# Attention in a one-core kernel: ScalarE's order changed and the grid split of a running sum made in every third step only

## The chip, the cores and the metric

The kernel runs on one core of one Trainium2 chip. The metric is the device time in microseconds (us) of one execution. The engines are named as in the profile: PE (TensorE), DVE (VectorE), ACT (ScalarE), POOL (GpSimd) and SP (SyncE, which only issues transfers here).

## The reference, cut to what matters

The model is a binarised convolution, an attention block and a mixture-of-experts block, for 8 sequences of 748 tokens. Only the attention matters for this change. It has 8 heads of width 64, so there are 64 heads in all over the batch, each 748 x 748:

```python
def qrt_damping(x):
    return jnp.sin(C1 * x) * jnp.exp(-(x * x) / PHI) + jnp.cos(C2 * x)

def ttt_filter(scores):
    int_scores = (jnp.abs(scores) * PHI_INT).astype(jnp.int32)     # PHI_INT = 1618
    mod9 = int_scores % 9
    chaos = (mod9 == 0) | (mod9 == 3) | (mod9 == 6)
    return scores * jnp.where(chaos, PHI_INV, 1.0)

scores = jnp.einsum('bhqd,bhkd->bhqk', q, k) / sqrt(64)
attn = jax.nn.softmax(ttt_filter(scores), axis=-1)
attn = attn * qrt_damping(attn)
ctx = jnp.einsum('bhqk,bhkd->bhqd', attn, v)
```

The filter multiplies a score by 0.618 when the integer part of 1618 times its size is divisible by three. The largest scores of a row decide its softmax, and a tiny difference in such a score can flip the filter. The kernel therefore computes the eight largest scores of every row a second time, with sums that imitate the rounding of the reference.

## The kernel before, in words

Four parts run one after the other: `tokens`, `projections`, `attention`, `experts`. The change is in `attention` alone.

**Layout.** A head's 748 query rows are six overlapping tiles of 128 rows (tiles 0 to 2 are half 0, tiles 3 to 5 half 1). `sc` holds the scores, `w1`, `w2` and `wi` are work arrays of the size of all six tiles, with eight extra columns per row for the eight candidates. `kv_c` holds the gathered key and value rows of the candidates (48 blocks of 128 rows, in two buffers that alternate by head).

**Order.** Each engine has its own hand-written `step(n, j, before, ahead)`, and semaphores join them. In step n the engines work on three heads: the exact candidate sums, the filter and the softmax maximum of head n, the damping and the product with v of head n-1, and the plain scores of head n+1. Steps 1 to 60 run in a loop two at a time, and the others are written out.

**DVE, step n.** `scales(n-1, 0)` inverts the softmax sums of a half (it waits for ACT's Exp of that half); `queries`, `grid_products` and `low_products` prepare exact products for half 0 (`grid_products` waits for ACT's `key_grid`); `fractions` masks a half of the turns (waits for ACT's L1019); `largest(n+1, 0)` finds the eight largest scores; `weigh` multiplies sine and Exp (L1229, waits for ACT's Sin) and then makes the weights (L1235 and L1237, waits for the cosine). Then come the products of half 1, `largest(n+1, 1)`, `rounded_steps`, the line L1275 that makes the remainder of the division by three in `w1` (it reads what ACT's L1057 left), `candidate_filter`, `finish(n-1)` (L1243, the head's result out of PSUM), and `filtered` (L1199 and L1203, waits for ACT's Abs L1064; it ends with L1206 once per half, which is what releases ACT's Exp).

**`rounded_steps`.** The sum over 64 products is carried in four lanes, so after a first add (L1145) there are 15 steps. Each step has five operations, each done for two halves of the candidates: `grid` = `acc` rounded to a grid (L1152, a tensor_scalar), `low` = `acc` - `grid` (L1157), `high` = `grid` + next product's main part (L1161), `low` += next small part (L1166), `acc` = `high` + `low` (L1170). Each instruction waits for the one two places earlier.

**ACT, step n.** Score copies of head n+1 out of PSUM, tiles 0 to 3 (L971); `waves(n-1)`: for each half the turns (L1019), the squares (L1022) and an Exp (L1024), then Sin for both halves (L1028) and the cosine (L1033); `key_grid(n, 1)` (L981); score copies of tiles 4 and 5; copies and diagonals for the product with v of half 0; Abs and division of head n (L1055, L1057); the same for half 1; the copies of the turned q and k of head n+2 (L959, L963); the Abs L1064; `key_grid(n+1, 0)`, which waits until the gather of half 0 of head n+1 has landed; then Exp of both halves of head n (L1009).

**PE.** Scores of head n+1 (L886) into two pairs of PSUM banks, so tile t waits until ACT has copied tile t-2; the product with v of head n-1 (L898, L907, L913); the transposes of q and k of head n+2 (L876).

**POOL.** `gather` issues 24 indirect transfers per half of a head (L854). Half h of head n+2 goes into the buffer that head n used, and it waits until all three tiles of that half of head n have been multiplied with v (`pv_ready`).

**SP.** It loads q and k of head n+2 when the exact products of head n are done, loads v when PE has finished head n-1, and stores the result that L1243 left.

Of the kernel before, what the change touches and what calls it, by code (L numbers as in the profile page):

```python
# [13 lines left out]
ALU = mybir.AluOpType  # L14
ACT = mybir.ActivationFunctionType
# [9 lines left out]
DK = 64  # L25
# [649 lines left out]
def attention(nc, s):  # L675
# [13 lines left out]
    TH = TILES // 2  # L689
    PC = TILES * CAND  # L690
    HC = TH * CAND
    SMALL_OPS = 10 * (DK // 4 - 1)
    TURN_GROUPS = 2 * TILES
    assert N % 2 == 0 and N >= 6
    with ExitStack() as ctx:
        def sb(name, shape, dt=F32):
# [23 lines left out]
        lanes = sb("lanes", [P, 4, PC, 4])  # L720
        pair = sb("pair", [P, PC, 2])
        w1 = sb("w1", [P, TILES, W])
        w2 = sb("w2", [P, TILES, W])
# [109 lines left out]
        @block.gpsimd  # L833
        def _(gp):
            gp.memset(ident[:, :], 0.0)  # L835
            gp.memset(biases[:, 0:1], -1.0 / 3.0)
            gp.memset(biases[:, 1:2], math.pi / 2.0)
            gp.memset(biases[:, 2:3], -(0.5 - 2.0 ** -25))
            gp.memset(biases[:, 3:4], -BELOW_PI)
            gp.memset(biases[:, 4:5], CUT_1)  # L840
            gp.memset(base[:, :], 0.0).then_inc(ident_ready, 1)
            gp.wait_ge(ident_ready, 1)
            gp.affine_select(out=ident[:, :], in_=ident[:, :], compare_op=ALU.not_equal, fill=1.0,
                             base=0, pattern=[[-1, P]], channel_multiplier=1).then_inc(ident_ready, 1)
            table = s["kv"].rearrange("b h r d -> (b h r) d")

            def gather(n, j, half, used):
                if used is not None:
                    wait_alone(gp, pv_ready, used, passed)
                wait_alone(gp, rows_ready, n * 2 + half + 1, passed)  # L850
                for i in range(HC):
                    at = half * HC + i
                    rows = row_of[:, at // CAND, at % CAND:at % CAND + 1]
                    gp.indirect_dma_start(kv_c[:, j, at, :], None, table,  # L854
                                          bass.IndirectOffsetOnAxis(rows, 0)).then_inc(gathered[half], 16)

            for n in range(2):
                for half in range(2):
                    gather(n, n, half, None)
            with gp.Fori(0, N // 2 - 1) as two:  # L860
                for j in range(2):
                    for half in range(2):
                        gather(two * 2 + j + 2, j, half, two * (2 * TILES) + (j * TILES + half * TH + TH))

        @block.tensor
        def _(pe):
# [84 lines left out]
        def _(act):  # L951
# [52 lines left out]
            def exponents(m):  # L1004

                for half in range(2):
                    act.wait_ge(max_ready, m * 2 + half + 1)
                    for t in tiles_of(half):
                        last = act.activation(w2[:, t, :], w2[:, t, :], ACT.Exp, bias=stats[:, 1, t:t + 1],  # L1009
                                              accum_out=stats[:, 2, t:t + 1])  # L1010
                    last.then_inc(exp_ready, 1)

            def waves(m):

                for half in range(2):
                    at = span(half)
                    act.wait_ge(inv_ready, m * 2 + half + 1)
                    for t in tiles_of(half):
                        last = act.activation(wi[:, t, :], w2[:, t, :], ACT.Copy, scale=stats[:, 4, t:t + 1])  # L1019
                    last.then_inc(turn_ready, 1)  # L1020
                    for t in tiles_of(half):
                        act.activation(w1[:, t, :], w2[:, t, :], ACT.Square, scale=stats[:, 3, t:t + 1])  # L1022
                    act.drain()
                    act.activation(w1[:, at, :], w1[:, at, :], ACT.Exp, scale=-1.0 / PHI)  # L1024
                for half in range(2):
                    at = span(half)
                    act.wait_ge(frac_ready, m * 2 + half + 1)
                    act.activation(wi[:, at, :].bitcast(F32), wi[:, at, :], ACT.Sin, scale=TURN_STEP,  # L1028
                                   bias=biases[:, 3:4]).then_inc(sin_ready, 1)
                for half in range(2):  # L1030
                    act.wait_ge(sin_used, m * 2 + half + 1)
                    for t in tiles_of(half):
                        last = act.activation(wi[:, t, :].bitcast(F32), w2[:, t, :], ACT.Sin,  # L1033
                                              scale=stats[:, 5, t:t + 1], bias=biases[:, 1:2])
                    last.then_inc(wave_ready, 1)

            def step(n, j, before, ahead):

                if ahead >= 1:
                    scores(n + 1, 1 - j, range(0, TH + 1))  # L1040
                if before:
                    waves(n - 1)
                if ahead < 0:
                    turned_weights(n - 1, 0)
                    turned_weights(n - 1, 1)
                    return
                key_grid(n, j, 1)
                if ahead >= 1:
                    scores(n + 1, 1 - j, range(TH + 1, TILES))
                if before:  # L1050
                    turned_weights(n - 1, 0)
                act.wait_ge(masked, n + 1)
# [17 lines left out]
            turned_qk(0)  # L1070
# [13 lines left out]
        def _(dve):  # L1084
# [51 lines left out]
            acc, grid, low, high = (lanes[:, i, :, :] for i in range(4))  # L1136

            def rounded_steps(n, j):

                def before_last(at):  # L1140
                    if at >= 2:
                        dve.wait_ge(small_ops, n * SMALL_OPS + at - 1)

                small = kv_c[:, j, :, 0:DK]
                dve.tensor_tensor(acc, main[:, :, 0:4], small[:, :, 0:4], ALU.add)  # L1145
                dve.drain()
                for i in range(4, DK, 4):
                    at = 10 * (i // 4 - 1)
                    for half in range(2):
                        c = cands(half)  # L1150
                        before_last(at + half)
                        dve.tensor_scalar(grid[:, c], acc[:, c], M_SCORE, M_SCORE, ALU.add,  # L1152
                                          ALU.subtract).then_inc(small_ops, 1)
                    for half in range(2):
                        c = cands(half)
                        before_last(at + 2 + half)
                        dve.tensor_tensor(low[:, c], acc[:, c], grid[:, c], ALU.subtract).then_inc(small_ops, 1)  # L1157
                    for half in range(2):
                        c = cands(half)
                        before_last(at + 4 + half)  # L1160
                        dve.tensor_tensor(high[:, c], grid[:, c], main[:, c, i:i + 4],  # L1161
                                          ALU.add).then_inc(small_ops, 1)
                    for half in range(2):
                        c = cands(half)
                        before_last(at + 6 + half)
                        dve.tensor_tensor(low[:, c], low[:, c], small[:, c, i:i + 4], ALU.add).then_inc(small_ops, 1)  # L1166
                    for half in range(2):
                        c = cands(half)
                        before_last(at + 8 + half)
                        dve.tensor_tensor(acc[:, c], high[:, c], low[:, c], ALU.add).then_inc(small_ops, 1)  # L1170
                dve.drain()

            def candidate_filter(j):
# [65 lines left out]
            def finish(m):  # L1239
# [3 lines left out]
                dve.tensor_tensor(out[:, :, :], ps[:, 7, 0:TILES * DK].rearrange("p (t d) -> p t d", d=DK),  # L1243
                                  stats[:, 3, :].unsqueeze(2).broadcast_to([P, TILES, DK]),
                                  ALU.mult).then_inc(out_ready, 1)

            def step(n, j, before, ahead):
# [27 lines left out]
                dve.scalar_tensor_tensor(w1[:, :, 0:S], wi[:, :, 0:S], -3.0, w1[:, :, 0:S], ALU.mult,  # L1275
                                         ALU.add).then_inc(rest_ready, 1)
# [352 lines left out]
```

## Time and profile before

| | us |
|---|---|
| median of 3 runs | 12757.14 (12755.49 to 12761.2) |
| the profiled execution, its own time | 12759.28 |
| its span in the profile | 12757.6 |
| attention's `rounded_steps`, first and last start | 5172.0 and 11909.0 |
| DVE busy over the whole span | 10528.1 (83%) |
| ACT busy over the whole span | 8486.6 (67%) |

The span is the stretch from the first to the last instruction that the profiler saw. Times in rows are counted from its start. In rows of a timeline the columns are the start (us), the duration (us), the engine, the line, the operation, what it writes and reads, how many instructions are merged in the row and, in square brackets, how long the engine sat idle before it and what ended that. In rows of waits they are the waiting instruction, what it waited for, the total in us, the number of times and the longest. A row of windows gives the stretch and its length, the busy time (and instructions) of PE, PE's weight loads, DVE, ACT and POOL, then PE's granted clock as a share of 2.4 GHz, the busy share of the DMA engines, and GB/s.

### The profile page before, as it was taken

How to read it: one execution, taken by the hardware profiler on the slowest of the kernel's cores; microseconds unless marked ns; L12 is line 12 of the kernel's file. 1: busy time of each engine (PE TensorE's matmuls, PEld its weight loads, DVE VectorE, ACT ScalarE, POOL GpSimd, SP SyncE). 2: the span in 40 equal slices, each digit the busy share in tenths (PEclk: the TensorE clock that was granted, in tenths of full speed). 3: DMA queues.
4: the chain of work that ended last, by engine and by line, in shares of the span. 5: the costliest groups of instructions: out<-in, count | busy, mean ns of one | idle time of the engine just before them, and what ended most of it. 6: DMA issues, size and time to landing. Idle time of an engine off the chain costs nothing. (4 is left out here: it accounts for less than half of the span.)

```text
span 12757.6 us, 137206 instructions
## 1 busy us (share of the span) xinstructions
PE 9197.1 (72%) x37498; PEld 7484.1 (59%) x37498; DVE 10528.1 (83%) x20352; ACT 8486.6 (67%) x11259; POOL 3888.0 (30%) x3197
## 2 busy tenths in 40 slices
PE   3799999999999999455555555555555555555588
PEld 2578877888778887344444444444444444444455
DVE  5688888888888888888888888888888888888532
ACT  0577777877777776566666666666666666666511
POOL 0000000000000000655555555555555555555310
PEclk7899999999999999555555555555555555555555
DMA  2100000000000000111111111111111111111100
GB/s 71 24 11 11 11 11 9 6 11 11 11 11 11 11 11 12 39 37 37 37 37 38 37 37 37 37 37 37 37 37 37 37 37 38 37 37 37 32 25 8
DMA packets 530647, 347.44 MB, mean 27 GB/s; under 512 B 471796, under 2 KB 472308, under 8 KB 529847
## 3 DMA queue, kind: packets, MB, share of 16 engines
q0 software_dynamic: 104576, 218.88, 6.5%
q1 hardware_dynamic: 425270, 120.39, 4.4%
q14 instruction: 604, 4.94, 0.1%
q8 instruction: 197, 3.23, 0.1%
HBM read 278.64 MB, written 60.31 MB: 27 GB/s over the span
## 5 line engine op out<-in xcount | busy, mean ns | idle before, releaser
L854 POOL DMA_INDIRECT b_kv_c<-kv,b_row_of x3072 | 3809.4, 1240 | 3023.2 <-PE b_ps L913 2065.5
L627 DVE SCALAR_TENSOR_TENSOR p_part<-p_grid,p_ps 128x1024 fp32r<-128x1024 f32 x3276 | 3996.3, 1221 | 603.9 <-ACT p_grid L642 602.7
L642 ACT ACTIVATE p_grid<-p_ps,p_m_col 120x1024 f32<-120x1024 f32 x3276 | 3650.5, 1116 | 1067.8 <-PE p_ps L663 1066.7
L657 PE MATMUL p_ps<-p_table,p_z_high 72*128 72x512 f32 x6656 | 2090.1, 395 | 84.7 <-DMA p_z_low<-z_cut 74.3
L663 PE MATMUL p_ps<-p_part,p_z_low 128*120 128x512 f32 x6552 | 2064.3, 396 | 0.0
L654 PE MATMUL p_ps<-p_part,p_unit 128*128 128x512 f32 x6552 | 2046.7, 393 | 0.0
L886 PE MATMUL b_ps<-b_k_t,b_q_t 64*128 64x374 f32 x1536 | 916.3, 777 | 1287.0 <-ACT b_sc L971 1245.3
L898 PE MATMUL b_ps<-b_ident,b_w 128*124 128x128 f32 (+1 forms) x2304 | 628.0, 423 | 1588.9 <-DVE b_w L1237 1588.9
L657 PEld LDWEIGHTS p_ps<-p_table,p_z_high 72*128 72x128 f32 x6656 | 1258.3, 189 | 378.3 <-issue 90.8
L913 PE MATMUL b_ps<-b_kv_c,b_diag 128*128 128x64 f32 x6144 | 1470.7, 421 | 0.0
L898 PEld LDWEIGHTS b_ps<-b_ident,b_w 128*124 128x124 f32 (+1 forms) x2304 | 491.7, 253 | 1658.3 <-DVE b_w L1237 1658.3
L886 PEld LDWEIGHTS b_ps<-b_k_t,b_q_t 64*128 64x128 f32 x1536 | 453.7, 304 | 1704.7 <-ACT b_sc L971 1298.2
L835 POOL MEMSET b_ident<- 128x128 f32 x1 | 0.2, 204 | 4693.5 <-POOLq L481 4693.5
L654 PEld LDWEIGHTS p_ps<-p_part,p_unit 128*128 128x128 f32 x6552 | 1233.0, 188 | 312.2
L913 PEld LDWEIGHTS b_ps<-b_kv_c,b_diag 128*128 128x128 f32 x6144 | 1403.0, 333 | 0.0
L663 PEld LDWEIGHTS p_ps<-p_part,p_z_low 128*120 128x120 f32 x6552 | 1196.5, 183 | 303.6
L907 PE MATMUL b_ps<-b_v,b_a_t 124*128 124x64 f32 (+1 forms) x4608 | 1095.3, 411 | 191.9 <-ACT b_a_t L990 191.9
L907 PEld LDWEIGHTS b_ps<-b_v,b_a_t 124*128 124x128 f32 (+1 forms) x4608 | 1071.2, 333 | 239.4 <-ACT b_a_t L990 239.4
L1001 ACT ACTIVATE b_diag<-b_ident,b_w 128x128 f32<-128x128 f32 x3072 | 973.7, 393 | 0.0
L1229 DVE TENSOR_TENSOR b_w<-b_w,b_wi 128x2268 f32<-128x2268 f32 x128 | 317.0, 2518 | 250.8 <-ACT b_wi L1028 250.8
L981 ACT ACTIVATE b_k_grid<-b_kv_c,b_biases 128x1536 f32<-128x1536 f32 x128 | 200.9, 1569 | 447.4 <-DMA b_kv_c<-kv,b_row_of 447.4
L990 ACT ACTIVATE b_a_t<-b_ps 124x384 f32<-124x384 f32 x384 | 187.0, 487 | 433.2 <-PE b_ps L898 433.2
(248 smaller groups left out, 12263.5 us busy)
## 6 DMA issues: line engine op xcount, KB each, us to landing
b_kv_c<-kv,b_row_of POOLq DMA_INDIRECT x3072, 2.5
p_z_high<-z_cut SPq DMA_DIRECT2D x832, 3.8 KB
p_z_high<-z_cut SPq DMA_DIRECT2D x832, 1.9 KB
p_z_low<-z_cut SPq DMA_DIRECT2D x832, 15.0 KB
b_k<-kv SPq DMA_DIRECT2D x384, 32.0 KB, 1.7
b_q<-q SPq DMA_DIRECT2D x384, 32.0 KB, 1.7
b_v<-kv SPq DMA_DIRECT2D x384, 32.0 KB
c_heads<-ctx POOLq DMA_DIRECT2D x48, 256.0 KB, 3.5
```

Source lines behind the costliest of these rows:

```text
L627: dve.scalar_tensor_tensor(banked(part[:, x, :]), banked(grid[:, x, :]), M_PROJ, total(x), ALU.subtract, ALU.subtract).then_inc(part_ready ...
L642: act.activation(banked(grid[0:ROWS, x, :]), total(x)[0:ROWS, :, :], ACT.Identity, bias=m_col[0:ROWS, :]).then_inc(grid_ready[x], 1)
L654: pe.matmul(total(x)[:, half, :], unit[:, :], part[:, x, 512 * half:512 * half + 512], start=False, stop=False, skip_group_check=True)
L657: pe.matmul(total(x)[:, half, :], z_high[0:TABLE_ROWS, x, slot, :], table[:, k // CHUNK, 512 * half:512 * half + 512], start=(k == 0), sto ...
L663: mm = pe.matmul(total(x)[0:ROWS, half, :], z_low[:, x, slot, :], moving, start=False, stop=True, skip_group_check=True)
L854: gp.indirect_dma_start(kv_c[:, j, at, :], None, table, bass.IndirectOffsetOnAxis(rows, 0)).then_inc(gathered[half], 16)
L886: mm = pe.matmul(ps[:, 2 * (t % 2) + half, 0:HALF], q_t[:, t, :], k_t[:, HALF * half:HALF * half + HALF], start=True, stop=True)
L898: mm = pe.transpose(ps[0:block_rows(kb), 4 + g % 3, P * i:P * i + P], w2[:, t, STRIDE * kb:STRIDE * kb + block_rows(kb)], ident[:, :])
L907: mm = pe.matmul(ps[:, 7, DK * t:DK * t + DK], a_t[0:block_rows(kb), g % 2, i, :], v[0:block_rows(kb), j, kb, :], start=(kb == 0), stop=False)
L913: mm = pe.matmul(ps[:, 7, DK * t:DK * t + DK], diag[:, part, i, :], kv_c[:, j, t * CAND + c, DK:], start=False, stop=(c == CAND - 1))
L1001: last = act.activation(diag[:, part, i, :], ident[:, :], ACT.Copy, scale=w2[:, t, c:c + 1])
L1229: dve.tensor_tensor(w1[:, at, :], w1[:, at, :], wi[:, at, :].bitcast(F32), ALU.mult).then_inc(sin_used, 1)
```

## The change

- ACT: two score copies of head n+1, then the turns of half 0, one score copy, the turns of half 1, then squares and Exps of both halves, then Sin of both; the fourth score copy now stands between Sin and cosine. The Abs L1064 stands ahead of the q and k copies. `key_grid(n+1, 0)` stands between the Exp of half 0 and the Exp of half 1.
- DVE: the rounding to the grid is done in steps 12, 24, 36, 48 and 60 only. In the other steps `high`, to which the last product was added, is what the grid value was. The remainder line (L1275 before) is issued after step 48 and no longer after the last one. `queries` stands ahead of `scales(n-1, 0)`, and `finish` behind `filtered`, with a drain after it.
- POOL: the gather waits for each tile's product with v by itself, and no longer for all three tiles of a half.

```diff
@@ gpsimd @@
             def gather(n, j, half, used):
-                if used is not None:
-                    wait_alone(gp, pv_ready, used, passed)
                 wait_alone(gp, rows_ready, n * 2 + half + 1, passed)
-                for i in range(HC):
-                    ...
+                for t in tiles_of(half):
+                    if used is not None:
+                        wait_alone(gp, pv_ready, used + (t + 1), passed)
+                    for c in range(CAND):
+                        gp.indirect_dma_start(kv_c[:, j, t * CAND + c, :], None, table,
+                                              bass.IndirectOffsetOnAxis(row_of[:, t, c:c + 1], 0)
+                                              ).then_inc(gathered[half], 16)
@@ scalar, waves @@
                 for half in range(2):
                     at = span(half)
-                    act.wait_ge(inv_ready, m * 2 + half + 1)
-                    for t in tiles_of(half):
-                        last = act.activation(wi[:, t, :], w2[:, t, :], ACT.Copy, scale=stats[:, 4, t:t + 1])
-                    last.then_inc(turn_ready, 1)
                     for t in tiles_of(half):
                         act.activation(w1[:, t, :], w2[:, t, :], ACT.Square, scale=stats[:, 3, t:t + 1])
...
                                    bias=biases[:, 3:4]).then_inc(sin_ready, 1)
+                if ahead >= 1:
+                    scores(m + 2, 1 - j, range(TH, TH + 1))
                 for half in range(2):
                     act.wait_ge(sin_used, m * 2 + half + 1)
@@ scalar, step @@
                 if ahead >= 1:
-                    scores(n + 1, 1 - j, range(0, TH + 1))
+                    scores(n + 1, 1 - j, range(0, 2))
                 if before:
-                    waves(n - 1)
+                    turns(n - 1, 0)
+                if ahead >= 1:
+                    scores(n + 1, 1 - j, range(2, TH))
+                if before:
+                    turns(n - 1, 1)
+                    waves(n - 1, j, ahead)
...
+                act.wait_ge(rest_ready, n + 1)
+                act.activation(w1[:, :, 0:S], w1[:, :, 0:S], ACT.Abs, bias=biases[:, 2:3]).then_inc(dist_ready, 1)
                 if ahead >= 2:
                     turned_qk(n + 2)
-                act.wait_ge(rest_ready, n + 1)
-                act.activation(w1[:, :, 0:S], w1[:, :, 0:S], ACT.Abs, bias=biases[:, 2:3]).then_inc(dist_ready, 1)
+                exponents(n, 0)
                 if ahead >= 1:
                     key_grid(n + 1, 1 - j, 0)
-                exponents(n)
+                exponents(n, 1)
@@ vector, rounded_steps @@
                 for i in range(4, DK, 4):
-                    at = 10 * (i // 4 - 1)
+                    if i % GRID_EVERY == 0:                      # GRID_EVERY = 12
+                        for half in range(2):
+                            ...
+                            dve.tensor_scalar(high[:, c], acc[:, c], M_SCORE, M_SCORE, ALU.add,
+                                              ALU.subtract).then_inc(small_ops, 1)
+                    of = main[:, :, 0:4] if i == 4 else high
                     for half in range(2):
-                        dve.tensor_scalar(grid[:, c], acc[:, c], M_SCORE, M_SCORE, ...)
+                        dve.tensor_tensor(low[:, c], acc[:, c], of[:, c], ALU.subtract).then_inc(small_ops, 1)
...
+                        dve.tensor_tensor(high[:, c], of[:, c], main[:, c, i:i + 4],
+                                          ALU.add).then_inc(small_ops, 1)
...
+                    if i == REST_AT:                             # REST_AT = 48
+                        rests(n)
@@ vector, step @@
+                if ahead >= 0:
+                    queries(j)
                 if before:
                     scales(n - 1, 0)
                 if ahead >= 0:
-                    queries(j)
                     grid_products(n, j, 0)
...
                 rounded_steps(n, j)
-                dve.wait_ge(trunc_ready, n + 1)
-                dve.scalar_tensor_tensor(w1[:, :, 0:S], wi[:, :, 0:S], -3.0, w1[:, :, 0:S], ...)
                 candidate_filter(j)
+                filtered(n, j)
                 if before:
                     finish(n - 1)
-                filtered(n, j)
```

## Rows read from the trace of the kernel before

**Rows 1.** Busy time by engine, granted clock and DMA over the attention stage.
```profile
5172.00:11909.00 6737.00, 3738.70 (x14921) 3197.78 (x14920) 5937.93 (x15403) 4576.23 (x7559) 3745.55 (x3009) 0.51 0.14 37
```

**Rows 2.** The first instruction of `rounded_steps`, one per head: durations, first and last start.
```profile
L1145 DVE TENSOR_TENSOR b_lanes<-b_main,b_kv_c x64: 345/349/360, 5172.0 to 11909.0; 128x192 f32<-128x192 f32 x64
```

**Rows 3.** Waits in the stretch 5300 to 11800 us (61 heads).
```profile
ACT b_k_grid L981 <- DMA b_kv_c<-kv,b_row_of: 378.2, 61, 9.8
...
DVE b_w L1229 <- ACT b_wi L1028: 233.4, 61, 3.8
...
DVE b_stats L1213 <- ACT b_w L1009: 215.7, 61, 7.2
...
DVE b_wi L1221 <- ACT b_wi L1019: 57.4, 61, 1.1
DVE b_w L1199 <- ACT b_w L1064: 51.9, 61, 1.0
```

**Rows 4.** Timeline of DVE, one head of the loop.
```profile
8060.37 0.35 DVE L1145 TENSOR_TENSOR b_lanes<-b_main,b_kv_c 128x192 f32<-128x192 f32 x1
...
8062.64 0.33 DVE L1152 TENSOR_SCALAR b_lanes<-b_lanes 128x96 f32<-128x96 f32 x2
8062.88 0.42 DVE L1157 TENSOR_TENSOR b_lanes<-b_lanes 128x96 f32<-128x96 f32 x2
...
8086.05 4.83 DVE L1275 SCALAR_TENSOR_TENSOR b_w<-b_wi,b_w 128x4488 f32<-128x4488 int32 x1
...
8093.52 0.56 DVE L1243 TENSOR_TENSOR b_out<-b_ps,b_stats 128x384 f32<-128x384 f32 x1
8094.98 2.50 DVE L1199 TENSOR_SCALAR b_w<-b_w 128x4488 f32<-128x4488 f32 x1 [0.91 <-ACT b_w L1064]
...
8100.36 0.17 DVE L1206 TENSOR_SCALAR b_stats<-b_stats 128x3 f32<-128x3 f32 x1
...
8103.20 0.17 DVE L1206 TENSOR_SCALAR b_stats<-b_stats 128x3 f32<-128x3 f32 x1
...
8108.43 1.76 DVE L1119 SCALAR_TENSOR_TENSOR b_kv_c<-b_k_grid,b_kv_c 128x1536 f32<-128x1536 f32 x1 [0.15 <-issue]
...
8134.12 4.95 DVE L1229 TENSOR_TENSOR b_w<-b_w,b_wi 128x2268 f32<-128x2268 f32 x2 [3.83 <-ACT b_wi L1028]
8139.55 2.52 DVE L1235 TENSOR_TENSOR b_w<-b_wi,b_w 128x2268 f32<-128x2268 f32 x1 [0.47 <-ACT b_wi L1033]
```

**Rows 5.** Timeline of ACT, the same head.
```profile
8084.50 1.23 ACT L959 ACTIVATE b_k_t<-b_ps 64x124 f32<-64x124 f32 x6 [4.80 <-PE b_ps L876]
...
8101.14 1.58 ACT L981 ACTIVATE b_k_grid<-b_kv_c,b_biases 128x1536 f32<-128x1536 f32 x1 [6.18 <-DMA b_kv_c<-kv,b_row_of]
...
8104.03 0.93 ACT L1009 ACTIVATE b_w<-b_w,b_stats 128x756 f32<-128x756 f32 x1
...
8109.49 1.45 ACT L971 ACTIVATE b_sc<-b_ps 128x748 f32<-128x748 f32 x2
8113.21 0.79 ACT L971 ACTIVATE b_sc<-b_ps 128x748 f32<-128x748 f32 x1 [2.27 <-PE b_ps L886]
...
8116.40 2.54 ACT L1019 ACTIVATE b_wi<-b_w,b_stats 128x756 int32<-128x756 f32 x3
...
8130.61 1.28 ACT L1028 ACT_TABLE_LOAD   x1
```

**Rows 6.** Timeline of ACT in the first head, where the Exp waits for DVE.
```profile
5206.89 1.28 ACT L1009 ACT_TABLE_LOAD   x1
5211.02 0.93 ACT L1009 ACTIVATE b_w<-b_w,b_stats 128x756 f32<-128x756 f32 x1 [2.85 <-DVE b_stats L1206]
```

**Rows 7.** Timeline of POOL, gathers of the same head.
```profile
8060.27 0.94 POOL L854 DMA_INDIRECT b_kv_c<-kv,b_row_of  x1 [33.36 <-PE b_ps L913]
...
8087.08 4.62 POOL L854 DMA_INDIRECT b_kv_c<-kv,b_row_of  x1 [0.30 <-issue]
```

**Rows 8.** Timeline of PE: the end of the first tile's product with v, one head later.
```profile
8151.05 1.92 PE L913 MATMUL b_ps<-b_kv_c,b_diag 128*128 128x64 f32 x8
```

More of the change, by code:

```diff
@@ L691, in attention @@
     HC = TH * CAND
-    SMALL_OPS = 10 * (DK // 4 - 1)
+    GRID_EVERY = 12
+    SMALL_OPS = 8 * (DK // 4 - 1) + 2 * ((DK - 1) // GRID_EVERY)
     TURN_GROUPS = 2 * TILES
+    REST_AT = 3 * DK // 4
     assert N % 2 == 0 and N >= 6
@@ L719, in attention @@
         main = sb("main", [P, PC, DK])
-        lanes = sb("lanes", [P, 4, PC, 4])
+        lanes = sb("lanes", [P, 3, PC, 4])
         pair = sb("pair", [P, PC, 2])
@@ L862, in _ @@
                     for half in range(2):
-                        gather(two * 2 + j + 2, j, half, two * (2 * TILES) + (j * TILES + half * TH + TH))
+                        gather(two * 2 + j + 2, j, half, two * (2 * TILES) + j * TILES)
         @block.tensor
@@ L1002, in turned_weights, with exponents, turns, waves @@
                     last.then_inc(diag_ready, 1)
-            def exponents(m):
-                for half in range(2):
-                    act.wait_ge(max_ready, m * 2 + half + 1)
-                    for t in tiles_of(half):
[L1009 to L1013, printed above, removed]
+            def exponents(m, half):
+                act.wait_ge(max_ready, m * 2 + half + 1)
+                for t in tiles_of(half):
+                    last = act.activation(w2[:, t, :], w2[:, t, :], ACT.Exp, bias=stats[:, 1, t:t + 1],
+                                          accum_out=stats[:, 2, t:t + 1])
+                last.then_inc(exp_ready, 1)
+            def turns(m, half):
+                act.wait_ge(inv_ready, m * 2 + half + 1)
+                for t in tiles_of(half):
+                    last = act.activation(wi[:, t, :], w2[:, t, :], ACT.Copy, scale=stats[:, 4, t:t + 1])
+                last.then_inc(turn_ready, 1)
+            def waves(m, j, ahead):
                 for half in range(2):
                     at = span(half)
-                    act.wait_ge(inv_ready, m * 2 + half + 1)
-                    for t in tiles_of(half):
-                        last = act.activation(wi[:, t, :], w2[:, t, :], ACT.Copy, scale=stats[:, 4, t:t + 1])
-                    last.then_inc(turn_ready, 1)
                     for t in tiles_of(half):
@@ L1048, in step @@
                 if ahead >= 1:
-                    scores(n + 1, 1 - j, range(TH + 1, TILES))
+                    scores(n + 1, 1 - j, range(TH + 1 if before else TH, TILES))
                 if before:
@@ L1134, in low_products, with rests @@
                 dve.drain()
-            acc, grid, low, high = (lanes[:, i, :, :] for i in range(4))
+            def rests(n):
+                dve.wait_ge(trunc_ready, n + 1)
+                dve.scalar_tensor_tensor(w1[:, :, 0:S], wi[:, :, 0:S], -3.0, w1[:, :, 0:S], ALU.mult,
+                                         ALU.add).then_inc(rest_ready, 1)
+            acc, low, high = (lanes[:, i, :, :] for i in range(3))
             def rounded_steps(n, j):
@@ L1146, in rounded_steps @@
                 dve.drain()
+                at = 0
                 for i in range(4, DK, 4):
-                    at = 10 * (i // 4 - 1)
+                    if i % GRID_EVERY == 0:
+                        for half in range(2):
+                            c = cands(half)
+                            before_last(at + half)
+                            dve.tensor_scalar(high[:, c], acc[:, c], M_SCORE, M_SCORE, ALU.add,
+                                              ALU.subtract).then_inc(small_ops, 1)
+                        at += 2
+                    of = main[:, :, 0:4] if i == 4 else high
                     for half in range(2):
@@ L1160, in rounded_steps @@
                         before_last(at + 4 + half)
-                        dve.tensor_tensor(high[:, c], grid[:, c], main[:, c, i:i + 4],
-                                          ALU.add).then_inc(small_ops, 1)
+                        dve.tensor_tensor(low[:, c], low[:, c], small[:, c, i:i + 4], ALU.add).then_inc(small_ops, 1)
                     for half in range(2):
@@ L1165, in rounded_steps @@
                         before_last(at + 6 + half)
[L1166 to L1169, printed above, removed]
                         dve.tensor_tensor(acc[:, c], high[:, c], low[:, c], ALU.add).then_inc(small_ops, 1)
+                    at += 8
+                    if i == REST_AT:
+                        rests(n)
+                assert at == SMALL_OPS
                 dve.drain()
@@ L1245, in finish @@
                                   ALU.mult).then_inc(out_ready, 1)
+                dve.drain()
             def step(n, j, before, ahead):
+                if ahead >= 0:
+                    queries(j)
                 if before:
```

9 lines of the change are left out of this document (removed).

## The prediction

> **What bounds the kernel now.** I looked first at where attention starts and ends and at the busy times in between. `rounded_steps` starts 64 times between 5172.0 and 11909.0, once per head [rows 2], so 63 gaps take 6737.0 us, 106.9 each, and 107.2 for a head of the loop. In that stretch DVE is busy 5937.9 us (88%), ACT 4576.2 (68%), POOL and PE 56% each [rows 1]. The other three parts of the kernel are untouched. PE's granted clock is 0.51 here, its level of 1.2 GHz [rows 1]; what PE does in this stage is mostly waited for by nobody, so I keep it as it is.
>
> Second, the waits of DVE. It waits for ACT at five places per head: 233.4 us in 61 heads for Sin (3.83 each), 215.7 for Exp (3.54), 57.4 for the turns (0.94), 51.9 for the Abs L1064 (0.85) [rows 3] and 0.47 for the cosine [rows 4]. That is 9.6 us per head. A head's time is therefore DVE's work (about 97.6, with the short gaps between dependent instructions) plus these waits. No gain is to be had elsewhere.
>
> Third, why ACT is late there. `key_grid` of the next head stands ahead of both Exps and waits for the gather: 378.2 us, 6.2 per head [rows 3]; in the head shown it starts at 8101.14, although DVE released the first Exp at 8100.53 (L1206, 8100.36 + 0.17) [rows 4, 5]. After the Exps ACT waits for PE's scores, 2.27 us for the third tile, and again for the fourth: the four copies, of 0.7 to 0.8 each, take from 8109.49 to 8116.40 [rows 5].
>
> **The new head, counted from the start of `rounded_steps` (8060.37 = 0).** Old marks: L1275 at 25.7, `filtered` (L1199) at 34.6, first L1206 done 40.2, second 43.0, L1119 at 48.1, the first multiply after Sin (L1229) at 73.75, the weights (L1235) at 79.2, next head 107.2 [rows 4].
>
> *Grid splits.* Ten of the 15 pairs of L1152 go. A pair holds DVE for 0.24 us (8062.64 to 8062.88) [rows 4]. The steps' whole time is 25.7 for one L1145 of 0.43 and 15 steps; at 1.59 a step (0.24 and four pairs at 0.34) that would be 24.3, so about 5% is lost in small stalls, some of them at these pairs: 2.4 to 2.9, I take 2.6. The in-place `high` adds no closer dependence than `low` and `acc` have now: each instruction still waits for the one two places back.
>
> *Remainder line and filter.* L1275 is moved, not removed. It will start near 18.8: 25.7 less three steps (4.3) less the eight or so splits ahead of it (2.2), less a drain. It needs L1057, which stands ahead of copies that are done by 8079.7 (8084.50 less 4.80 idle [rows 5], mark 19.3), so it isn't late. Then the Abs runs on ACT for 4.1 (L1275 ends at 8090.88, L1199 starts at 8094.98 [rows 4]) and ends near 27.7. DVE reaches `filtered` after 25.7 - 2.6 + 7.5 (from L1275 to L1243, 8086.05 to 8093.52 [rows 4]) = 30.6, so the Abs is hidden with 2.9 to spare, and both the wait of 0.9 and `finish` (0.56) are out of the way. The first L1206 is done 5.55 later (8094.98 to 8100.53), at 36.1, the second at 39.0.
>
> *ACT from there.* The table load no longer stands behind the gather: in the first head it was done before the Exp's wait ended (5206.89 + 1.28, then 2.85 idle until L1206) [rows 6]. With the q and k copies (2.4) over at 30.1 it lies in idle time. Then: three Exps 2.8 (six take 8104.03 to 8109.49 [rows 5]), `key_grid` 1.5 (starts at 38.9, done 40.4), three Exps 2.7 (43.1), two score copies 1.4 (44.5), turns of half 0 2.45 (47.0), one copy 0.7 (47.7), turns of half 1 2.45 (50.1), squares and Exps 9.3 (8116.40 to 8130.61 is 14.2, less 4.9 of turns [rows 5]) to 59.4, table load and first Sin 3.5 (8130.61 to 8134.12) to **62.9**. PE's third tile comes 2.9 after the first copy ends (8109.49 + 0.79 to 8113.21), thus at 46.8, just before ACT wants it at 47.0: both PE waits are covered by turns. From the first L1206 to Sin this is 26.8 where it was 33.6.
>
> *The gather.* `key_grid` wants half 0 at 38.9, and today it lands at 40.8 (8101.14), so the reorder alone would leave 1.9 of the wait. Now the gather of a half starts when the last tile of the half is multiplied, 8060.27 or one head later 8167.5 [rows 7]; with one wait per tile it starts at 8153.0 (8151.05 + 1.92 [rows 8]), 14 us earlier, and gives eight transfers work for 10 us per tile while the next tile's product needs 7. I count it as landed well before 38.9. Its cover is that slack of over 10 us; gone, it would cost 1.9.
>
> *DVE beside it.* The second L1206 at 39.0, `finish` with its new drain 0.65, `queries` and `scales` 1.5 (8103.37 to 8108.43 less 3.54 of waiting): 41.1, after `key_grid`'s 40.4. From L1119 to L1229 DVE works 25.7 less 3.83 and 1.0 of waits = 20.9, so it stands at L1229 at 62.0 and waits 0.9 for Sin. Then 4.95, and the cosine: the fourth score copy stands ahead of it, so that it starts 0.1 to 0.2 later and the wait is 0.6. The weights start at 68.5 instead of 79.2, and from there to the next head nothing changes (28.0): 96.5. The same by terms: 2.6 of splits and 9.6 - 0.9 - 0.6 = 8.1 of waits, less 0.1 for the drain, make **10.6 us per head**, with 0.5 either way.
>
> *Sum.* 63 gaps x 10.6 = 668 us. The first and last heads differ by some us and the last head's end by less than 1, which I leave out. 12759.3 - 668 = 12091 for the profiled execution; it lies 2 us above the median, so 12090.
>
> **Two rules of the Trainium skill.** Row first: a gather took 4.62 us and not 0.94 when it fell beside L1275 (8087.08, L1275 from 8086.05) [rows 4, 7]; POOL is the one that was held, and pairs of L1152 beside gathers took 0.33 [rows 4]. "SBUF — State Buffer", section "Who interferes with whom", says that a tensor_scalar in its two-port mode and a GpSimd instruction exclude each other for a whole instruction, and that the one issued first wins. By that rule DVE could be the one held, now that gathers run beside more of its work; that is rival C. Second, "ScalarE: Activation LUTs", "Table sets: the hidden batching unit": copy and identity are in every set. Copies did follow Exp with no load (8109.49) [rows 5]; that Identity does too, no row shows. By the page rival B can't come; without it, B stands as priced.
>
> **Rivals.**
>
> A. *Waits go entirely.* If Sin and cosine come in time too and the splits are worth 2.9, a head gains 9.6 + 2.9 - 0.1 = 12.4: 11976. Against: the chain of 26.8 is nearly all ACT's own work.
>
> B. *Table reloads.* If Identity between the Exps needs its own load, two loads of 1.28 enter the chain that ends in Sin: 63 x 2.56 = 161 less, 12251.
>
> C. *POOL's port holds DVE.* If each of the ten instructions L1152 that are left waited half a gather (0.47), 4.7 per head: 12386. Gathers already start together with the steps (8060.27 [rows 7]), and the pair at 8062.64 shows nothing like it.
>
> D. *Only the splits pay.* The waits turn up again elsewhere, for one at L1229 because ACT has as much to do: 63 x 2.6 = 164, 12595. Against: ACT has 32% idle, and its chain lost two waits and a table load.
>
> E. *Slower.* The q and k copies stand behind the Abs now. PE can start the next scores at 30.1 instead of 26.6 and needs under 6 us for the two tiles that ACT wants at 43.1, so 7 are spare. If the loads of q and k, which now share the DMA queues with an earlier gather, came over 7 us later than that, ACT and then DVE would wait; above 18 (7 and the 10.6) the head is slower than before, and at 20 it is 63 x 2 = 126 slower: 12885. DMA is 14% busy [rows 1], which speaks against it.
>
> **How the numbers follow.** Forecast 0.81, with 12040 to 12150 of its own (0.5 per head is 32, the rest for edges and stalls); A 0.04, B 0.04, C 0.04, D 0.05, E 0.02. The range for 8 in 10 is 12030 to 12200: up towards partial cases of B and C, down towards A. A measurement here can tell about 0.2% (26 us). Faster 0.97, same 0.01, slower 0.02: of the cases only E isn't faster, and 0.01 of D is for a gain that other stalls eat up to under 26 us.
>
> **What would show it.** Gaps between starts of L1145 of 96 to 97; L1152 with 640 instructions and not 1920; no `key_grid` wait for the gather; L1213 and L1199 without waits, L1229 with about 1 and L1235 with about 0.6; two table loads a head. Wrong would be: a DVE wait over 2 us at any place, four loads a head, or DVE's own instructions longer than in these rows.

## The result and the profile after

The changed kernel takes 12547.49 us (median of 4, 12542.75 to 12561.04) against 12759.17 for the kernel before on the same chip. The ratio is 0.9835, 95% interval 0.9818 to 0.9852, so it is faster by 212 us, 1.7%. I had forecast 12090 with a range of 12030 to 12200: the sign was right, and the gain a third of what I had summed.

The starts of `rounded_steps` in the changed kernel (its first add is now line L1163):

```profile
L1163 DVE TENSOR_TENSOR b_lanes<-b_main,b_kv_c x64: 345/348/358, 5172.1 to 11690.8; 128x192 f32<-128x192 f32 x64
```

63 gaps take 6518.7 us, 103.5 a head where it was 106.9 [rows 2] and I had forecast 96.3. So 3.4 us per head came, and 7.2 did not. The windows over the stage (its columns are those of [rows 1]) show what changed:

```profile
5172.00:11700.00 6528.00, 3771.93 (x14966) 3195.04 (x14964) 5777.65 (x14197) 4556.10 (x7575) 4820.01 (x3009) 0.51 0.15 38
```

DVE has lost 160 us of work, as it should (ten pairs of splits in 64 heads are 1280 instructions). But POOL, whose 3009 instructions are exactly as many as before, is busy for 4820 us and not 3745.6 [rows 1]. It issues the same 48 gathers a head, and each takes longer. In the page's list of groups, one line each for the kernel before and the kernel after (busy time and mean in ns of one, then idle time before them):

```profile
L854 POOL DMA_INDIRECT b_kv_c<-kv,b_row_of x3072 | 3809.4, 1240 | 3023.2 <-PE b_ps L913 2065.5
```
```profile
L855 POOL DMA_INDIRECT b_kv_c<-kv,b_row_of x3072 | 4883.9, 1590 | 1726.8 <-issue 913.6
```

The mean went from 1240 to 1590 ns. With the 0.3 us between two of them, 48 take 91 us of a head of 103.5: POOL is no longer the idle engine that I took it for. The waits of the changed kernel, 5300 to 11500 us, 60 heads, show who pays:

```profile
ACT b_k_grid L983 <- DMA b_kv_c<-kv,b_row_of: 783.6, 120, 10.2
POOL b_kv_c L855 <- PE b_ps L915: 765.4, 68, 12.9
...
PE b_ps L909 <- ACT b_a_t L992: 668.4, 120, 9.6
...
DVE b_kv_c L1131 <- ACT b_k_grid L983: 299.9, 87, 4.8
...
DVE b_q_grid L1122 <- issue: 111.4, 30, 4.1
DVE b_w L1254 <- ACT b_wi L1032: 68.7, 60, 1.4
...
DVE b_w L1260 <- ACT b_wi L1039: 31.6, 60, 0.5
```

`key_grid` waits for gathers twice per head now (120 times, 13.1 us a head; before it was once, 6.2 [rows 3]). DVE has two waits that it did not have: 5.0 us a head for `key_grid` and 1.9 ahead of `queries` (e7 and e9 show what this one is), together 6.9 of the missing 7.2. The waits for Exp, the turns and the Abs are gone, and those for Sin (1.15) and the cosine (0.53) are near the 0.9 and 0.6 of the sum.

**How a late gather comes round again.** One head of the changed kernel, first POOL, then ACT, then PE:

```profile
8149.42 2.29 POOL L855 DMA_INDIRECT b_kv_c<-kv,b_row_of  x1 [0.30 <-issue]
8164.43 0.95 POOL L855 DMA_INDIRECT b_kv_c<-kv,b_row_of  x1 [12.71 <-PE b_ps L915]
```
```profile
8153.46 1.57 ACT L983 ACTIVATE b_k_grid<-b_kv_c,b_biases 128x1536 f32<-128x1536 f32 x1 [10.02 <-DMA b_kv_c<-kv,b_row_of]
8154.94 1.46 ACT L973 ACTIVATE b_sc<-b_ps 128x748 f32<-128x748 f32 x2
8156.29 0.49 ACT L992 ACTIVATE b_a_t<-b_ps 124x384 f32<-124x384 f32 x1
```
```profile
8156.84 1.54 PE L909 MATMUL b_ps<-b_v,b_a_t 124*128 124x64 f32 x6 [9.37 <-ACT b_a_t L992]
...
8161.69 1.92 PE L915 MATMUL b_ps<-b_kv_c,b_diag 128*128 128x64 f32 x8
```

The last gather of half 1 ends at 8151.7. `key_grid(n, 1)` starts at 8153.5; behind it in ACT's queue stand the copies for the product with v, so PE gets the first tile at 8156.8 and ends it at 8163.6; only then may POOL start the next head's gathers (8164.4). That is a closed loop: 92 us of gathers (8059.7 to 8151.7) and 12.7 us for the way through ACT and PE make 104.7, the time of this head (heads of the loop take 103.2 and 104.9 in turn). Sin is no link of it, and DVE is one only through how long it makes a gather.

**Why a gather takes longer.** POOL and DVE of the changed kernel at the same time, one head inside `rounded_steps` (L1171 is the split, L1151 the remainder line, the rest of that stretch two-input adds and subtractions):

```profile
8072.99 3.99 POOL L855 DMA_INDIRECT b_kv_c<-kv,b_row_of  x1 [0.30 <-issue]
8077.28 1.50 POOL L855 DMA_INDIRECT b_kv_c<-kv,b_row_of  x1 [0.30 <-issue]
8079.09 0.95 POOL L855 DMA_INDIRECT b_kv_c<-kv,b_row_of  x1 [0.30 <-issue]
...
8081.81 3.99 POOL L855 DMA_INDIRECT b_kv_c<-kv,b_row_of  x1 [0.30 <-issue]
8086.11 8.28 POOL L855 DMA_INDIRECT b_kv_c<-kv,b_row_of  x1 [0.30 <-issue]
```
```profile
8075.96 0.33 DVE L1171 TENSOR_SCALAR b_lanes<-b_lanes 128x96 f32<-128x96 f32 x2
...
8077.55 0.42 DVE L1178 TENSOR_TENSOR b_lanes<-b_lanes 128x96 f32<-128x96 f32 x2
8078.12 0.43 DVE L1182 TENSOR_TENSOR b_lanes<-b_lanes,b_main 128x96 f32<-128x96 f32 x2
...
8084.78 0.33 DVE L1171 TENSOR_SCALAR b_lanes<-b_lanes 128x96 f32<-128x96 f32 x2
...
8086.38 4.82 DVE L1151 SCALAR_TENSOR_TENSOR b_w<-b_wi,b_w 128x4488 f32<-128x4488 int32 x1
...
8093.15 0.42 DVE L1187 TENSOR_TENSOR b_lanes<-b_lanes,b_kv_c 128x96 f32<-128x96 f32 x2
8093.66 0.43 DVE L1191 TENSOR_TENSOR b_lanes<-b_lanes 128x96 f32<-128x96 f32 x2
8094.01 0.46 DVE L1171 TENSOR_SCALAR b_lanes<-b_lanes 128x96 f32<-128x96 f32 x2
```

The gather that starts at 8072.99 ends at 8076.98, one us after the split at 8075.96 begins; the one at 8081.81 ends at 8085.80, one us after the split at 8084.78. A short pause of DVE does it too: the gather at 8077.28 ends at 8078.78, 0.8 us after DVE ran dry at 8077.97 (it went on at 8078.12). And the one at 8086.11, held through the remainder line and the steps behind it, ends at 8094.39, which is 0.8 us after the pause of 0.09 at 8093.57, and not one us after the split at 8094.01.

All heads from 5300 to 11200 us bear this out. Of the 317 gathers inside the steps that took over 1.1 us, 228 ended 0.9 us after the start of a split's second half, and 86 ended 0.8 us after a pause. After a split the next gather was held again in 194 of 200 cases; after a pause it went through in at most 1.0 us in 85 of 86, as the one at 8079.09 does. So between two breaks of the chain one free gather can pass, and behind a split mostly none. Why a pause gives more than a split stays open.

In the kernel before a split came every 1.6 us, and a gather beside the steps took up to 1.3. Over ten heads (7000 to 8072 and 7000 to 8047 us) I sorted the gathers by the DVE line that ran at their middle. Beside the steps there were 18 a head with 1.10 us each; now there are 9 with 1.82 each. Beside the remainder line there were two with a mean of 2.9 us (one of 4.6), and now there is one of 8.5. So a round gets less done in the steps, and its end now lies beside the long multiplies L1254, L1260 and L1262, where 6 a head take 2.3 us each; in the kernel before no gather was there.

### The profile page after: what moved, and what is told of

Read it like the earlier page. It is cut to its first block and busy times, and to the rows that moved or that the text cites. A ratio compares the mean times of both kernels' runs of the same rounds, so it can differ in the third digit from the quotient of the medians.

```text
span 12541.1 us, 135316 instructions
## 1 busy us (share of the span) xinstructions
PE 9215.7 (73%) x37498; PEld 7462.9 (60%) x37498; DVE 10356.5 (83%) x19072; ACT 8463.3 (67%) x11259; POOL 4962.6 (40%) x3197
## 5 line engine op out<-in xcount | busy, mean ns | idle before, releaser
L855 POOL DMA_INDIRECT b_kv_c<-kv,b_row_of x3072 | 4883.9, 1590 | 1726.8 <-issue 913.6
L1131 DVE SCALAR_TENSOR_TENSOR b_kv_c<-b_k_grid,b_kv_c 128x1536 f32<-128x1536 f32 x128 | 225.2, 1759 | 356.7 <-ACT b_k_grid L983 356.6
L1010 ACT ACTIVATE b_w<-b_w,b_stats 128x756 f32<-128x756 f32 x384 | 350.0, 912 | 200.4 <-DVE b_stats L1231 200.4
```

The source lines that it names most:

```text
L855: gp.indirect_dma_start(kv_c[:, j, t * CAND + c, :], None, table, bass.IndirectOffsetOnAxis(row_of[:, t, c:c + 1], 0)).then_inc(gathered[h ...
```

## The experiments

The kernel before was run beside each set, with medians of 12756 to 12765. The time of a head is the gap between first adds of `rounded_steps`, averaged over 63. Each edit is shown against the kernel that its heading names, the changed one where it names none.

| kernel | median us | ratio to before (95%) | us a head | mean gather, us |
|---|---|---|---|---|
| before | 12759 | | 106.9 | 1.24 |
| changed | 12547.49 | 0.9835 (0.9818 to 0.9852) | 103.5 | 1.59 |
| e1, split in every step | 12324.48 | 0.9657 (0.9640 to 0.9673) | 100.1 | 1.29 |
| e2, fewer splits alone | 13374.21 | 1.0483 (1.0465 to 1.0500) | 116.4 | 1.41 |
| e3, small one-input instruction | 12175.58 | 0.9540 (0.9524 to 0.9556) | 97.7 | 1.35 |
| e4, half the gathers | 12157.39 | 0.9525 (0.9509 to 0.9541) | 97.5 | 1.81 |
| e5, one gather wait per half | 12886.01 | 1.0095 (1.0078 to 1.0112) | 109.0 | 1.43 |
| e6, remainder line last | 12279.23 | 0.9625 (0.9609 to 0.9642) | 99.5 | 1.32 |
| e7, loop of four | 12110.53 | 0.9488 (0.9472 to 0.9504) | 96.7 | 1.36 |
| e8, drain instead | 12307.96 | 0.9644 (0.9628 to 0.9660) | 99.8 | 1.26 |
| e9, loop of six | 12105.72 | 0.9487 (0.9471 to 0.9503) | 96.6 | 1.37 |
| e10, small two-input instruction | 12187.79 | 0.9550 (0.9534 to 0.9565) | 97.9 | 1.35 |
| e11, tile waits alone | 12523.64 | 0.9820 (0.9804 to 0.9837) | 103.4 | 1.27 |

**e1: the splits back, all else as changed.**

```diff
-    GRID_EVERY = 12
+    GRID_EVERY = 4
```

> The changed kernel with the grid split back in every step, all other changes kept (order, gather, moved remainder line). Theory P (the gather is now the loop that sets a head's time, and its transfers are held on POOL while DVE issues two-input adds without a one-input instruction between them): gathers beside the steps return from about 2.5 us to about 1.3, POOL's busy time falls from 77.7 us a head to 65 to 70, and the kernel gets faster than the changed one although DVE has 2.6 us more work per head: about 12420. Rival W (the gather is slow only because more of it now lies beside the weights' long multiplies): POOL stays above 75 us a head and the kernel is at 12547 to 12711. Rival D (DVE's own work and its loop's jump set the time): 12547 + 63 x 2.6 = 12711.

12324, that is 223 us faster than the changed kernel, with 640 x 2 more instructions on DVE. The windows of the stage:

```profile
5172.00:11400.00 6228.00, 3840.21 (x14814) 3191.51 (x14813) 5847.82 (x15252) 4487.14 (x7485) 3860.27 (x2978) 0.50 0.16 40
```

POOL is busy 3860 us in 62 heads, 62 a head and not 76. `key_grid` no longer appears among the waits for a gather. Theory P held, with a size larger than I expected (12420). W and D are out: W (a gather is slow only beside the long multiplies) had POOL above 75 us a head, and D had 12711.

**e2: fewer splits in the kernel before, nothing else.**

```diff
-                for i in range(4, DK, 4):
-                    at = 10 * (i // 4 - 1)
+                at = 0
+                for i in range(4, DK, 4):
+                    if i % GRID_EVERY == 0:        # GRID_EVERY = 12
+                        ...                        # the split, as in the changed kernel
+                    of = main[:, :, 0:4] if i == 4 else high
```

> The kernel before with the split in every third step and nothing else changed. Theory P: 20 of the 24 gathers of half 0 lie beside the steps here and key_grid waits for the last of them, so with fewer splits they land later by about 8 us, and the first Exp and the head with them: 107.2 + 5 to 8, in all about 13100. Rivals W and D: 63 x 2.6 = 164 us faster, 12595.

13374: less work on the busiest engine makes the kernel 4.8% slower. The waits, 5300 to 11400 us, 52 heads:

```profile
ACT b_k_grid L982 <- DMA b_kv_c<-kv,b_row_of: 969.4, 52, 18.7
DVE b_stats L1219 <- ACT b_w L1010: 830.6, 52, 16.1
```

`key_grid` waits 18.6 us a head for the gather (6.2 before [rows 3]), and DVE 16.0 for Exp (3.5 before). The gather moved by 12.4 us where I had expected about 8.

**e3: a small instruction where a split is left out.** It writes one column that nobody reads.

```diff
+                    else:
+                        dve.tensor_scalar(breath[:, :], biases[:, 0:1], 1.0, None, ALU.mult)
                     of = main[:, :, 0:4] if i == 4 else high
```

> The changed kernel with a tensor_scalar of one column, whose result nobody reads, in each of the ten steps without a split. Theory P: it lets the gathers through as a split does and costs DVE about 0.1 us each, 1 us a head: POOL 65 to 70 us a head, about 12350, faster than with all splits. Rivals W and D: 63 x 1 = 63 us slower than the changed kernel, 12610.

12176, faster by 372 than the changed kernel, where I had expected about 12350. The instruction and the one behind it, timeline of DVE:

```profile
8019.45 0.16 DVE L1176 TENSOR_SCALAR b_breath<-b_biases 128x1 f32<-128x1 f32 x1
8019.52 0.42 DVE L1181 TENSOR_TENSOR b_lanes<-b_lanes,b_main 128x96 f32<-128x96 f32 x2
```

The next instruction starts 0.07 us after it, 0.7 a head at most. That buys the gathers' way through. Against e1 it is 149 us faster, 2.4 a head, which is what the ten splits cost beyond it.

**e10 and e8: what must the break be?** The same instruction with two inputs (`tensor_tensor` of two columns of `biases`), or a drain in its place:

```diff
-                        dve.tensor_scalar(breath[:, :], biases[:, 0:1], 1.0, None, ALU.mult)
+                        dve.tensor_tensor(breath[:, :], biases[:, 0:1], biases[:, 1:2], ALU.add)   # e10
+                        dve.drain()                                                                # e8
```

> The kernel with the ten small instructions, but with two inputs each (a tensor_tensor of one column). If the kind of instruction decides (two inputs from SBUF hold the gather): POOL near 77 us a head, about 12600. If any interruption of the chain does: 12176.

> The changed kernel with a drain of DVE where a split is left out, and no small instruction. If gathers only need a gap between two-input instructions: as with the small instruction, POOL near 67 us a head, 12150 to 12250. If they need an instruction with one input: POOL near 77 us a head and about 12560.

Both let the gathers through (mean 1.35 and 1.26 us), at 12188 and 12308 us; the drain's kernel I had expected at 12150 to 12250. So for the break the number of inputs doesn't decide; a short instruction or a gap in the chain of full-sized ones does. The drain frees POOL most and is still 132 us slower than e3, 2.1 a head; of these, 1.5 are waits of DVE for its last result:

```profile
DVE b_lanes L1180 <- DVE b_lanes L1193: 91.3, 472, 0.5
```

**e4: half the gathers.** From the third head on this kernel leaves out every second candidate, and `key_grid` waits for half as many landings (that line is not shown). The sums over the other candidates are then not those of the reference.

```diff
-                    for c in range(CAND):
+                    for c in range(0, CAND, 1 if used is None else 2):
```

> The changed kernel with only every second candidate gathered from the third head on (24 transfers a head and not 48); the other candidates' rows keep what was there, so the sums over them are not those of the reference. Theory P: POOL needs some 40 us a head and key_grid waits for no gather; a head takes the 96.5 us that the sum without gather waits gave, plus what is left of the jump at the end of DVE's loop (4 us in every second head), so 96.5 to 98.5: about 12170. Theory D: unchanged, 12547.

12157, 97.5 a head. `key_grid` waits for no gather, and all other parts of the sum are left standing. This is the check of the sum, which is 96.3 for the mean of 63 gaps (96.5 for a head of the loop), and it holds within 1.2; the jump that I had left out (below, 1.8 a head here) is more than that. It also checks the term for the splits: e1 has them, e4 hasn't, DVE waits for no `key_grid` in either, and 100.1 less 97.5 is 2.6.

**e5: e3 with one gather wait per half.**

```diff
-                for t in tiles_of(half):
-                    if used is not None:
-                        wait_alone(gp, pv_ready, used + (t + 1), passed)
+                if used is not None:
+                    wait_alone(gp, pv_ready, used + (half * TH + TH), passed)
+                for t in tiles_of(half):
```

> The kernel with the ten small one-input instructions (12176, 97.7 us a head), but the gather waits once per half for all three tiles, as in the kernel before. The prediction said that this is worth 1.9 us a head where gathers are not slowed: the half lands at 40.8 and key_grid wants it at 38.9. If that is right: 12176 + 120 = 12296. Rival: the gather of half 1 then also lands too late for its key_grid and the loop through POOL returns: over 103 us a head, above 12500.

12886, slower than the kernel before (by the sum it would have been 12296, by the rival over 12500), although the steps let gathers through. My price of 1.9 us a head was wrong by a factor of six: it is 11.3 (109.0 less 97.7). In POOL's timeline the gathers of one round end at 8081.6 and the next begin at 8107.9:

```profile
8079.32 2.29 POOL L856 DMA_INDIRECT b_kv_c<-kv,b_row_of  x1 [0.30 <-issue]
8107.86 0.94 POOL L856 DMA_INDIRECT b_kv_c<-kv,b_row_of  x1 [26.26 <-PE b_ps L916]
```

The same loop again: with three tiles in it the way through ACT and PE is 26 us instead of 13.

**e11: tile waits alone, in the kernel before.**

```diff
-                if used is not None:
-                    wait_alone(gp, pv_ready, used, passed)
...
+                    if used is not None and at % CAND == 0:
+                        wait_alone(gp, pv_ready, used + (at // CAND + 1), passed)
```

> The kernel before with one wait per tile in the gather and nothing else changed. The gather then lands over 10 us earlier, key_grid's wait of 6.2 us ahead of the Exps goes, and DVE's wait for Exp (3.5 us) with it, in part replaced by the wait for the Abs and table load: 2.5 to 3.5 us a head, 12540 to 12600. Rival: gathers moved beside DVE's long instructions are slowed so that nothing is won: 12700 or more.

12524, 233 us faster, by itself as much as the whole change brought, and a little more than the 12540 to 12600 that I had expected. `key_grid` waits for no gather in the stretch. DVE's wait for Exp, 3.5 us a head before, is 50.6 + 34.0 us in 59 heads, 1.4 each (the wait for Sin fell from 3.8 to 3.0, that for the turns from 0.9 to 0.6):

```profile
DVE b_stats L1213 <- ACT b_w L1009: 50.6, 17, 3.1
...
DVE b_stats L1213 <- issue: 34.0, 12, 2.9
```

**e6: e3 with the remainder line behind the steps.**

```diff
-                    if i == REST_AT:
-                        rests(n)
...
                 rounded_steps(n, j)
+                rests(n)
                 candidate_filter(j)
```

> The kernel with the ten small instructions and the remainder line back behind the steps, all else as changed. By the prediction's sum the Abs on ACT (4.1 us) is then covered by only the candidate filter and DVE waits about 1 to 1.5 us for it, and so does the chain to Sin: 12176 + 63 x 1.3 = 12258. Rival: the remainder line between the steps holds a gather for 6 us, and taking it out of the gather's stretch gives that back: 12176 or less.

12279 (expected 12258), 104 us slower than e3. DVE waits 91.5 us in 62 heads for the Abs, 1.5 each:

```profile
DVE b_w L1225 <- ACT b_w L1074: 91.5, 62, 1.5
```

So moving that line early is worth 1.6 us a head, by the way that the prediction gave.

**e7 and e9: DVE's loop with four and with six steps in it**, on top of e3.

```diff
-            with dve.Fori(0, N // 2 - 2) as two:
-                for i in range(2):
-                    step(two * 2 + i + 1, 1 - i, True, 2)
+            with dve.Fori(0, (N // 2 - 2) // 2) as four:
+                for i in range(4):
+                    step(four * 4 + i + 1, (1 + i) % 2, True, 2)
```

> The kernel with the ten small instructions, with DVE's loop holding four steps and not two (15 turns and not 30). Theory J: the 3.5 to 4 us for which DVE sits idle ahead of the query grid in every second head are the jump back to the loop's start, which the kernel before hid behind the wait for Exp; half of them go, 15 x 3.7 = 55 us: 12120. Rival: the idle time belongs to finish or its drain and stays, 12176.

> The kernel with the ten small instructions and DVE's loop of six steps, so 10 turns of the loop instead of 15: 5 x 3.7 = 18 us below the loop of four, 12092. If long loop bodies cost something of their own (instructions fetched late), it stays at 12110 or is slower.

12111 and 12106. The idle time ahead of `queries`, in each of the three kernels in turn (e3, e7, e9):

```profile
DVE b_q_grid L1123 <- issue: 106.2, 30, 3.9
```
```profile
DVE b_q_grid L1123 <- issue: 46.0, 15, 3.8
```
```profile
DVE b_q_grid L1123 <- issue: 29.4, 10, 3.4
```

It comes once per turn of the loop (30, 15 and 10 times), so it is the jump: 3.5, 3.1 and 2.9 us on average, the last number of a row being the longest. From two to four steps the kernel gave back 65 us (I had expected 55). From four to six it was 5 us of the 18 expected, within the spread of the runs, although the idle time shown fell by 16.6; where the rest went is not shown. These two are the fastest kernels of the study, 5.1% below the kernel before.

## Why the prediction was wrong, step by step

- *Grid splits: 2.6 us a head.* The term was right as DVE's work: e1 against e4 gives 2.6. But I counted the split only by what it took from DVE. It was also what let POOL work, and in e2 the 164 us that it should have won turned into a loss of 612 (13374 against 12762).
- *The gather: "I count it as landed well before 38.9."* This is the step that failed, in two ways. First, I took the durations of gathers from the rows of before and used them beside other DVE instructions: the row of 4.62 us beside L1275 [rows 7] was in my hands and I drew no general conclusion. Second, I checked half 0 only. Half 1 has to be there for `key_grid(n, 1)`, and what stands behind that on ACT is what frees the next gather. With the mean of before the loop would still have been short: 48 x (1.24 + 0.30) + 12.7 = 87 us, well under 96.3. With 1.59 it is 103.4, and it sets the head: 103.5. So the missing check alone would have cost nothing here, and the price of a gather is what failed. e5 shows the loop closed the other way, by 26 us through ACT and PE instead of 12.7. My own sign of being wrong, a DVE wait of over 2 us, came true at L1131: 299.9 us in 87 times, 3.4 each.
- *Two rules and rival C.* I read the Trainium skill's port rule ("SBUF — State Buffer", "Who interferes with whom") for whether DVE would be held. It is mostly POOL that was held, and that was on the path; the trace's 3.99 and 8.28 us agree with the exclusion that this section of the Trainium skill describes, though it speaks of one instruction and here a whole chain held the gather. The Trainium skill ties it to the kind of DVE instruction. For the break the kind did not matter: in e10 a small two-input instruction served as well. For what holds a gather it does: beside L1101, L1104 and L1110 (the search for the largest scores) a gather took 0.95, and beside L1224, a tensor_scalar of 128x4488, 2.8. C as I put it (0.47 at every split) did not occur, but something like it was there, and in the kernel before too: most splits take 0.20 us, yet 101 of 568 (5300 to 11200 us) took 0.25 to 0.43, and each of these ended within 0.1 us after a gather did. That is 0.3 us a head; before it was 288 of 1650 splits and 1.0 us a head. No reload of a table came: two per head, as before, which fits the Trainium skill's rule in "ScalarE: Activation LUTs", "Table sets: the hidden batching unit".
- *Remainder line and filter, ACT from there, DVE beside it.* These held. The marks of one head of the changed kernel, which answer to [rows 4] (`filtered` begins with L1224; L1231 is the old L1206; L1131 the old L1119):

```profile
8068.53 0.35 DVE L1163 TENSOR_TENSOR b_lanes<-b_main,b_kv_c 128x192 f32<-128x192 f32 x1
...
8098.68 2.49 DVE L1224 TENSOR_SCALAR b_w<-b_w 128x4488 f32<-128x4488 f32 x1
...
8106.89 0.17 DVE L1231 TENSOR_SCALAR b_stats<-b_stats 128x3 f32<-128x3 f32 x1
...
8111.64 0.36 DVE L1122 TENSOR_SCALAR b_q_grid<-b_q 128x384 f32<-128x384 f32 x1 [4.00 <-issue]
...
8113.24 1.76 DVE L1131 SCALAR_TENSOR_TENSOR b_kv_c<-b_k_grid,b_kv_c 128x1536 f32<-128x1536 f32 x1
```

  Counted from the first add, the remainder line started at 17.9 (18.8 forecast), `filtered` at 30.2 (30.6), and the second L1231 was done at 38.5 (39.0). L1131 came at 44.7 and not at 41.1; the row above it shows the jump in between. With the gathers halved a head takes 97.5 against 96.3.
- *What the sum lacked:* the jump at the end of DVE's loop, 3.7 us in every second head (111.4 us in 30 times). In the kernel before it lay behind the wait for Exp of 3.5 us; e11 shows it coming out (the L1213 rows with "issue") when that wait goes. In the changed kernel it shows too, but the loop through POOL sets the head's time, so it costs little there.
- *Rivals.* None had the real course, a slower gather on POOL through a loop of POOL, ACT and PE. D (only the splits pay) came nearest by its number, 12595, by luck: the splits alone lose (e2).

The parts of the change then stand like this: tile waits alone give 233 us (e11), all without the fewer splits gives 438 (e1 against its before), and the fewer splits take 223 of that away again unless a break replaces them.

## What to carry to other kernels

Before removing instructions from the busiest engine, look at what runs on POOL beside them: take the duration of its instructions beside each kind of DVE work, not their mean. A buffer that an engine frees and another refills makes a closed loop through every queue in between; add it up and compare it with the head's time that you forecast, not with the one you have. And a wait that goes away may have covered a loop's jump.

## What the runs showed of the hardware that was not expected

- A chain of two-input DVE instructions of 128x96, each starting 0.17 us after the last and taking 0.25, held the issue of an indirect transfer on POOL until the chain broke: 3.99 us instead of 0.94, and 8.28 with an instruction of 128x4488 in the chain. A pause of 0.09 to 0.15 us, or one instruction of a single column (0.07 us), let it through; it ended 0.8 to 1.0 us later.
- DVE seems to be held as well, for less: tensor_scalars of 128x96 that took 0.25 to 0.43 us and not 0.20 ended within 0.1 us after a gather did, 101 of 101 in the changed kernel and 286 of 288 in the one before.
- A jump back in DVE's loop left DVE idle for 2.9 to 3.7 us on average when nothing covered it, with two heads in the loop's body (3.7 in the changed kernel, 225 instructions of DVE a head) as with six (2.9 in e9).
